# GpSimd waits for the landing of one pair's gathered rows before it issues the gathers of the next

**Profile.** One profiled execution on the slowest core, in us unless ns is written; L12 is line 12 of the kernel. 1 busy time (PEld: TensorE's weight loads), 2 busy tenths in 40 slices (PEclk: granted clock), 3 DMA queues, 4 the chain that ended last, 5 costly groups with the idle time before them and its releaser, 6 DMA issues.

```text
span 1443.3 us, 14745 instructions
## 1 busy us (share of the span) xinstructions
PE 1075.8 (75%) x5031; PEld 796.1 (55%) x5032; DVE 576.3 (40%) x1086; ACT 562.2 (39%) x629; POOL 797.6 (55%) x840
## 2 busy tenths in 40 slices
PE   3647887778777877777877787868778777786785
PEld 2625555556655555555555565645555564465465
DVE  1415433344344243343334434434334334334336
ACT  1326444343443344334434434433434434433431
POOL 7270556556556556566656655656646556555530
PEclk8768878777887777877778777787777889677776
DMA  6442333324233243333423423323323243233200
GB/s 182 142 131 97 104 106 104 112 86 135 86 93 128 82 128 93 97 115 96 130 78 97 129 83 114 109 84 128 95 86 121 91 129 94 90 120 93 82 23 18
DMA packets 70428, 148.38 MB, mean 103 GB/s; under 512 B 17511, under 2 KB 45350, under 8 KB 63686
## 3 DMA queue, kind: packets, MB, share of 16 engines
q1 hardware_dynamic: 41126, 89.26, 18.3%
q0 software_dynamic: 26624, 54.58, 14.1%
q10 hardware_dynamic: 2592, 3.48, 0.7%
HBM read 140.85 MB, written 6.40 MB: 102 GB/s over the span
## 4 chain that ended last, share of the span: by engine, by line
PE 46%; another core or an unknown queue 23%; ACT 12%; issue 11%; DVE 5%; DVEq 2%; ACTq 1%
PE psM L774 13%; PE psS L731 13%; PE psE L798 8%; PE psH L786 7%; ACT tw L589 5%; ACT h L528 3%; DVE efw L1063 2%; ACT h L597 2%; PE psT L751 1%; DVEq L345 1%; PE psS L718 1%; DVE h L1046 1%; ACT eaT L565 1%; PE psS L719 1%
## 5 line engine op out<-in xcount | busy, mean ns | idle before, releaser
L466 POOL DMA_INDIRECT gathered<-node_table,src_e x800 | 766.4, 958 | 583.2 <-DVE h L1046 315.0
L731 PE MATMUL psS<-onehot,h 128*128 128x64 f32 x1656 | 285.5, 345 | 165.6 <-ACT h L528 100.8
L731 PEld LDWEIGHTS psS<-onehot,h 128*128 128x128 f32 x1656 | 272.8, 257 | 185.3 <-issue 107.9
L597 ACT ACTIVATE h<-psH,be_c 128x1024 f32<-128x1024 f32 x104 | 115.9, 1114 | 643.8 <-remote 334.0
L1046 DVE TENSOR_TENSOR h<-psM,gathered 128x1024 f32<-128x1024 f32 (+1 forms) x104 | 122.8, 1183 | 560.5 <-remote 337.8
L774 PE MATMUL psM<-wn,efw 128*128 128x128 f32 x1664 | 301.8, 355 | 10.6 <-issue 7.3
L774 PEld LDWEIGHTS psM<-wn,efw 128*128 128x128 f32 x1664 | 285.5, 266 | 9.1 <-issue 5.1
L798 PE MATMUL psE<-h,we 128*128 128x512 f32 x416 | 234.6, 679 | 31.1 <-issue 30.7
L589 ACT ACTIVATE tw<-ew,bt_c,wt_c 128x1024 f32<-128x1024 f32 x104 | 233.0, 2241 | 12.4 <-DVE efw L1063 7.2
L1063 DVE SCALAR_TENSOR_TENSOR efw<-psE,be_c,tw 128x1024 f32<-128x1024 f32 x104 | 133.2, 1281 | 158.8 <-PE psE L798 99.2
L798 PEld LDWEIGHTS psE<-h,we 128*128 128x128 f32 x416 | 77.4, 205 | 181.9 <-issue 181.8
(11 more groups left out here) (109 smaller groups left out, 353.9 us busy)
## 6 DMA issues: line engine op xcount, KB each, us to landing
ew<-in_edge_weight SPq DMA_DIRECT2D x52, 1024.0 KB
ea<-in_edge_attr SPq DMA_DIRECT2D x52, 512.0 KB
gathered<-node_table,src_e POOLq DMA_INDIRECT x800
x_sb<-in_x SPq DMA_DIRECT2D x6, 512.0 KB
out_y<-x_sb ACTq DMA_DIRECT2D x12, 256.0 KB
node_table<-gathered SPq DMA_DIRECT2D x7, 256.0 KB, 2.6
node_table<-h SPq DMA_DIRECT2D x4, 256.0 KB
h<-in_x,raw_e POOLq DMA_INDIRECT x16
```

The lines of the kernel that those rows point to most:

```text
L466: pool.indirect_dma_start(to, None, rows, bass.IndirectOffsetOnAxis(index, 0)).then_inc(landed, 16)
L597: nc.scalar.activation(h1[:, s % 2, :], psH[:, :, :].rearrange("p r e -> p (r e)"), ACT.Relu, bias=be1_c[:, :]).then_inc(h1_ready, 1)
L731: return nc.tensor.matmul(to, h[:, (k - SUM_LAG) % BODY * PAIR + q, t * C:(t + 1) * C], onehot[:, (k - SUM_LAG) % 2, q * TILES + t, :], st ...
```

**Starting point.**

| what | value |
|---|---|
| time, median of 3 runs | 1446.33 us (1438.57 to 1451.16) |
| the profiled execution | 1445.07 us, span 1443.3 us |
| mean granted TensorE clock | 0.773 of full speed |
| TensorE matmul busy | 1075.8 us, 75% |
| VectorE, ScalarE busy | 576.3 us, 562.2 us |
| GpSimd busy | 797.6 us, 55% |
| gathers from the table (L466) | 800, median 947 ns, first start 67.5 us, last 1391.6 us |
| adds of gathered rows (L1046) | first start 146.6 us, last 1426.7 us |
| DMA queue of the gathers | 54.58 MB, 14.1% of the 16 engines |
| DMA queue of the loads | 89.26 MB, 18.3% of the 16 engines |

**Reference program.**

```python
row, col = src, dst                                   # E = 106250
ef  = relu(edge_attr @ We1 + be1) @ We2 + be2         # (E,64) -> (E,128) -> (E,128)
ef  = ef * sigmoid(edge_weight[:, None] @ Wt + bt)
msg = relu(concatenate([x[row], ef], 1) @ Wn1 + bn1) @ Wn2 + bn2
out = segment_sum(msg, col, 6250) + x
y   = layernorm(x + out)
```

**Change tried.** From the second pair of the loop on, GpSimd waits for one more semaphore: the one that counts the landed gathers of the pair in front, which has to have reached its full count. Each of the four places has its own semaphore, raised by 16 for every gather that has landed; eight gathers make 16 * TILES * PAIR = 128 per pair.

```diff
             for p in range(RAW // PAIR, PAIRS):
                 if p >= RAW // PAIR + BODY:
                     pool.wait_ge(pre_ready, p - (BODY - 1))
                     pool.nop(nofuse=True)
+                if p > RAW // PAIR:
+                    pool.wait_ge(gather_in[(p - 1) % BODY], (p - 1) // BODY * (16 * TILES * PAIR))
+                    pool.nop(nofuse=True)
                 for q in range(PAIR):
                     for t in range(TILES):
```

**Forecast.** The prediction took TensorE's pace of 12.93 us per pair as the bound, with GpSimd's 11.7 to 12.0 us hidden under it. The terms summed to no change, 0 to 5 us either way: 1444 us, range 1425 to 1460.

**Outcome.** Run time went down by 7.2%.

The changed kernel takes 1337.15 us (median, 1331.13 to 1342.86), against 1448.74 us beside it on the same chip: a ratio of 0.928, with a 95% interval of 0.925 to 0.932. It is faster by 7.2%. Fast runs are compared with fast runs throughout, save for the kernel that waits after every four gathers, which has a single run, and the one with the shorter pause, where one of four runs was fast (1285.32 us) and the profiled one was not.

What follows compares the result with a forecast made beforehand.

Steps and rivals of the forecast that it cites:

- the step time of 12.93 us: Steady part, pairs 4 to 103: each step handles one pair in 12.93 us, a pace set by TensorE.
- waits in it that nothing local explained: Waits within TensorE's pace of 12.93 us per pair that the profile attributes to nothing local.
- the sum was zero: Whole kernel: no change on the path, 0 to 5 us either way.
- a few per cent for what couldn't be accounted for: Adds after gather bursts: unaccounted effects could move the time either way; shorter bursts might save a few per cent.
- the right sign of it: Several adds begin under 3 us after a gather burst ends, 723.62 behind 720.81 among them; shorter bursts may start them earlier.
- everything over 1% faster: Whole kernel: the outcome of a time faster by over 1%, given a chance of 0.20.
- 11.7 to 12.0 us per pair: GpSimd's need per pair with the added wait: 11.7 us, or 12.0 on the mean with edge loads, under 12.93.
- The ten microseconds for eight gathers: GpSimd's issue of one pair's gathers: starts 1.25 us apart, so 10.0 us per pair.
- a share for the edge loads: While edge loads run, about 8 of 26 us, queues share the engines: 1 us more there.
- the claim that GpSimd would stay off the path: GpSimd's gather issue isn't on the path; about 2.8 us per pair are idle, and 11.7 us stays under 12.93.
- the landing tail: After a pair's last gather: last packets about 1.2 us later, 1.7 us with the signal and the wake-up.
- being late with one pair costs nothing: Gathered rows are wanted some four steps after their place comes free, so one late pair is absorbed.

**Why the prediction was wrong.**

The main cause: long unbroken runs of GpSimd's gathers hold back TensorE's semaphore signals, and the wait cuts the runs from often 16 gathers to 8. How late a signal is, is the recorded time of the semaphore's update less the modelled end of the matmul. In the kernel before the signals came up to 10.9 us late (from 148 us on), 2.2 us on the mean; with the wait up to 5.0 us, 0.9 us on the mean. With GpSimd issuing no gathers and the same bytes, of fixed rows, loaded by SyncE, they came 0.02 us late and the kernel took 1040 us, where the kernel before took 1421 us beside it; with 800 gathers of 4 bytes a row by GpSimd added to that, it took 1469 us.

- That the step time of 12.93 us was TensorE's own pace: this is the step that failed. The prediction saw waits in it that nothing local explained (23% of the chain that ended last) and carried them over as a fixed part of the pace. They were the effect of the very instructions that the change spaces out; with the wait the step took 12.05 us, and with no gathers by GpSimd 9.20 us. The trace before had signs of it: while GpSimd was idle, from 108 to 148 us, the adds came every 7.7 to 9.6 us, and all of their waits but the first ended with the matmuls' recorded ends; from 148 us on, with GpSimd busy, steps took up to 18.9 us, and 330.9 us of the adds' waits ended on nothing that the profile knows.
- That the sum was zero, with a few per cent for what couldn't be accounted for: the effect on the path was 112 us. The prediction named the right sign of it, that adds begin soon after a burst of gathers ends and shorter bursts may let them begin earlier. But it had no mechanism for it, left it out of the sum, and gave everything over 1% faster a chance of 0.20. The measured 1337 us lie 88 us below the low end of its range, 1425 to 1460 us.
- That GpSimd would need 11.7 to 12.0 us per pair: it needed 12.38 us. The ten microseconds for eight gathers held; the gap between the last gather of a pair and the next one was 2.46 us on the mean, where 1.7 us, and 2.0 us with a share for the edge loads, was taken. This is no longer hidden behind a step of 12.93 us, and GpSimd sets the end: its gathers are 46% of the chain. So the claim that GpSimd would stay off the path was wrong too; 12.38 us would still have been under 12.93 us, but the path got shorter.
- That the landing tail is about 1.2 us until the last packet, and 1.7 us with the signal and the wake-up: the first part held, the second was too short. In one undisturbed pair the last data moved some 1.3 us after the end of the last gather, but the next gather began 2.38 us after it, and in no pair less than 2.19 us.
- That being late with one pair costs nothing, because rows are wanted four steps later: this wasn't put to the test as meant. GpSimd lost its lead, and the adds now wait 323.5 us for landings.
- The start counted as well and wasn't looked at. Before, GpSimd issued 32 gathers in one run, which ended at 107.17 us, and an add of the first pairs waited 22.9 us, until 112.59 us. Now it begins at 83.76 us. Of this, 25.1 us are left at the first add of gathered rows.

That a pause is what counts, and not the wait as such, was shown from both sides. A fixed pause of 2.92 us after every eight gathers, with no wait for any landing, brought 3.2%, with much the same delays as the change (0.8 us); the same wait aimed at the pair two back, which makes no pause, took 1428 us beside 1421. A wait after every four gathers removed the delays, but the kernel took 1646 us (a single run), since GpSimd became the limit at 15.7 us per pair.

Four things stay open. Whether GpSimd's writing of descriptors or the completion signals of its gathers hold TensorE's signals wasn't separated; only the amount of their data is ruled out. Whether a pause helps by itself or by letting the gathers in flight land wasn't separated either: the pause of 2.92 us is longer than the waits for landings in the changed kernel (2.46 us on the mean), and the one of 1.8 us, after which the hold went on, is shorter. Every run lists a span and a clock from the profiler's records, so whether the recording has a share in the hold can't be told from them. And since the ends of matmuls are modelled, it isn't shown for every case that the matmuls had ended and only the signal was held; where four signals came 0.06 us apart for groups that take 0.6 to 2.0 us, it is.

The Trainium skill, page DMA: Bandwidth & Descriptors, section "SWDGE vs HWDGE vs iDMA", says that for a DMA issued from GpSimd its cores write the descriptors into rings in SBUF, while those from SyncE and ScalarE never touch that path. The runs agree with such a division: with plain loads by SyncE the kernel took 1040 us, and with small gathers by GpSimd beside them 1469 us. The Trainium skill, page SBUF — State Buffer, section "Who interferes with whom", says "DMA never contends with a compute engine". It says this of the ports to SBUF, and no run here shows a shared port. It can't be carried over to the time of a kernel: here gathers issued by GpSimd delay what TensorE's matmuls release, and TensorE's signals come 2.2 us late on the mean.

**What to carry to other kernels.**

Where waits end on nothing that the profile knows, compare stretches in which one other engine is idle with those in which it is busy, and look at the recorded semaphore updates beside the modelled ends, before such waits are taken as part of an engine's pace. Where GpSimd issues gathers back to back beside matmuls that signal other engines, try a short pause every few gathers: too few pauses leave the signals late, too many make GpSimd the limit, and here a pause of 1.8 us after 8 gathers (1285 to 1313 us) was better than one of 2.9 us (1377 us), with the kernel before at 1421 us beside both. The larger gain lies in fewer gathers issued by GpSimd: without them, and with fixed rows in place of those of the edges, this kernel took 1040 us.

**What the runs showed of the hardware.**

- Behind the modelled ends of its matmuls, TensorE's semaphore updates were up to 10.9 us late with runs of up to 16 gathers, and up to 22.8 us with the run of 32 at the start; those of VectorE and ScalarE never over 0.013 us.
- The hold builds up: 0.02 us on the mean for matmuls that end in the first two gathers of a run, 0.6 in the third and fourth, 2.5 in the fifth to eighth, 5.8 in the ninth to sixteenth. 147 of 204 late updates came after the run's last gather had ended. A pause of 2.9 us clears the hold (0.02 us after it), one of 1.8 us doesn't (1.27 us).
- An indirect gather of 128 rows takes GpSimd the same time with 4 bytes a row (median 944 ns) as with 512 (947 ns).
- The mean granted clock went with the share of the span in which TensorE was busy: 0.735 at 68% (a wait after every four gathers), 0.773 at 75% before, 0.803 at 76% after, 0.890 at 86% with no gathers by GpSimd.
